# A ternary-weight feed-forward and attention kernel: the reciprocals moved to GpSimd, two buffers for the context rows, twice as many weight units turned by TensorE, and a new order at the start

### What does this kernel compute?

```python
def _bitlinear(x, w_latent):
    scale = clip(mean(abs(w_latent), axis=1, keepdims=True), 1e-05, None)
    tern = clip(round(w_latent / scale), -1.0, 1.0)
    return x @ (tern * scale).T
h = _bitlinear(x, w_fc) + gate * (x @ v.T @ fast_b.T @ u.T)   # hidden 4096, rank 16
r = maximum(h, 0.0)
ffn = _bitlinear(r * r, w_proj)

x = x + layernorm(attn(layernorm(x), Wq, Wk, Wv, Wo))         # 16 heads, 516 context rows
x = x + layernorm(ffn(layernorm(x)))
```

### Which lines change?

GpSimd computes the reciprocals `rthr` itself, as a power with exponent -1, where VectorE did it in `over`. The context rows get a second place, in the weight buffer `wsl[1]`, whose first weights are loaded only after the last rows are normalized. Of every four fc units two (n % 4 of 1 and 3) are turned by TensorE and copied by ScalarE, where one was. The thresholds of the first four units are made one at a time, each with its own turned and copied piece of u. x and u are loaded sooner in the queue, the rows of tile 1 are loaded and normalized earlier, two of its four turned rows are copied by VectorE instead of ScalarE, and from unit 30 to 34 relu and square come before the sums of absolute values. Cut to the changed lines and their neighbours:

```diff
-XROWS = {11: 0, 13: 1, 15: 2, 17: 3}
-BY_PE = [n for n in range(NFU) if n % 4 == 2]
+DONE = [n + 1 if n < GRP else GRP + n // GRP for n in range(NUNIT)]
+XROWS = {6: 0, 10: 1, 14: 2, 18: 3}
+BY_PE = [n for n in range(NFU) if n % 4 in (1, 3)]
+EVAC = {n: k + 1 for k, n in enumerate(BY_PE)}
 TURN_AT = [16 * len([m for m in range(n % 3, n + 1, 3) if m not in BY_PE])
...
-STATS = {25: 4, 26: 5, 27: 6, 28: 7}
+STATS = {12: 4, 16: 5, 20: 6, 24: 7}
...
+        utb = fcb[2][:].bitcast(BF16)
...
+        crow = [lrow[:], wsl[1][:].bitcast(F32)]
         yA = ctxT[:, 0:2 * D].bitcast(F32)
...
         d_out = [sem("d_out0"), sem("d_out1")]
-        d_row = sem("d_row")
+        d_row = [sem("d_row0"), sem("d_row1")]
         d_msk = sem("d_msk")
...
         g_us = sem("g_us")
-        v_rt = sem("v_rt")
         g_own = sem("g_own")
...
         a_xt = sem("a_xt")
+        v_xt = sem("v_xt")
         v_y = sem("v_y")
...
             wload(0)
+            sync.dma_start(us[:], t_u[:, :]).then_inc(d_us, 16)
             load(xs[1], 1, d_xs[1])
             wload(1)
-            wload(2)
             sync.dma_start(x0[0], t_x[256:384, :]).then_inc(d_x0[0], 16)
-            wload(3)
-            sync.dma_start(us[:], t_u[:, :]).then_inc(d_us, 16)
             sync.dma_start(x0[1], t_x[384:512, :]).then_inc(d_x0[1], 16)
-            for n in range(4, 7):
+            for n in range(2, 7):
                 wload(n)
...
-                if g > 0:
-                    gp.wait_ge(v_lnr, g)
-                gp.dma_start(lrow[0:GROWS[g], :],
+                if g > 1:
+                    gp.wait_ge(v_lnr, g - 1)
+                gp.dma_start(crow[g % 2][0:GROWS[g], :],
                              t_ctx[g * 128:g * 128 + GROWS[g], :]
-                             ).then_inc(d_row, 16)
+                             ).then_inc(d_row[g % 2], 16)
...
-            def group(g):
-                gp.wait_ge(a_abs, GRP * g + GRP)
-                c = slice(GRP * g, GRP * g + GRP)
+            def group(g, lo=0, n=GRP):
+                gp.wait_ge(a_abs, GRP * g + lo + n)
+                c = slice(GRP * g + lo, GRP * g + lo + n)
                 if g < NFU // GRP:
...
                                      ALU.mult).then_inc(g_thr, 1)
+                    settled(gp.tensor_tensor(rthr[:, c], thr[:, c],
+                                             cvec[:, 5:6].broadcast_to(
+                                                 (128, n)), ALU.pow))
                     if g > 1:
-                        gp.wait_ge(p_ut, g - 1)
-                    gp.wait_ge(v_rt, g + 1)
+                        gp.wait_ge(p_ut, DONE[GRP * (g - 2) + GRP - 1])
+                    at = (g % 2) * GRP + lo
                     gp.tensor_tensor(
-                        usd[:, (g % 2) * GRP * R:(g % 2 + 1) * GRP * R
+                        usd[:, at * R:(at + n) * R
                             ].rearrange("p (c r) -> p c r", r=R),
                         us3[:, c, :],
-                        rthr[:, c].unsqueeze(2).broadcast_to((128, GRP, R)),
+                        rthr[:, c].unsqueeze(2).broadcast_to((128, n, R)),
                         ALU.mult).then_inc(g_us, 1)
...
             gp.wait_ge(d_us, 16)
-            for g in range((NFU + NPU) // GRP):
+            gp.wait_ge(d_cv, 16)
+            for n in range(GRP):
+                group(0, n, 1)
+            for g in range(1, (NFU + NPU) // GRP):
                 group(g)
...
             rows(0)
+            rows(1)
             gp.dma_start(mask[:], t_mw[:, :]).then_inc(d_msk, 16)
             gp.dma_start(msB[:], t_ms[:, :]).then_inc(d_msk, 16)
-            rows(1)
             weights(0, piece(t_wk, 0))
-            rows(2)
+            for g in range(2, NG):
+                rows(g)
+            gp.wait_ge(v_lnr, NG)
             weights(1, piece(t_wq, 0))
-            for g in range(3, NG):
-                rows(g)
             for q in range(4):
...
                     te.wait_ge(v_lr, NFU)
-                if i == 2:
-                    te.wait_ge(a_ut, 1)
                 for dc in range(DCN):
...
                 if n in BY_PE:
-                    te.wait_ge(a_ev, n // 4 + 1)
+                    te.wait_ge(a_ev, EVAC[n])
                 else:
...
                 if j == 1:
-                    te.wait_ge(a_xt, 2 * NSUB)
+                    te.wait_ge(a_xt, NSUB + 2)
+                    te.wait_ge(v_xt, 2)
                     return
...
-                te.wait_ge(g_us, g + 1)
-                te.wait_ge(a_xt, NSUB if g > 0 else 2)
-                if g > 0:
-                    te.wait_ge(a_ut, g)
-                if g > 1:
-                    te.wait_ge(a_ev, g - 1)
+                te.wait_ge(g_us, DONE[GRP * g])
+                te.wait_ge(a_xt, NSUB)
+                te.wait_ge(a_ut, DONE[GRP * g - 1])
+                last = [m for m in BY_PE if m <= max(1, GRP * (g - 1))]
+                if last:
+                    te.wait_ge(a_ev, EVAC[last[-1]])
                 for k in range(GRP):
...
+            def ut_one(n):
+                te.wait_ge(g_us, n + 1)
+                te.transpose(utb[0:16, n * 128:n * 128 + 128],
+                             usd[:, n * R:n * R + R],
+                             identb[:]).then_inc(p_ut, 1)
...
                 c = ((g % 2) * GRP + k) * 128
-                te.wait_ge(a_ut, g + 1)
+                te.wait_ge(a_ut, DONE[n])
                 if n > 1:
...
                 te.wait_ge(v_ab, n + 1)
-                te.wait_ge(a_ut, min(n // GRP + 2, NFU // GRP))
+                te.wait_ge(a_ut, DONE[min(n + GRP if n > 1 else 3,
+                                          NFU - 1)])
+                if EVAC[n] > 1:
+                    te.wait_ge(a_ev, EVAC[n] - 1)
                 for blk in range(DCN):
...
                     te.wait_ge(d_idf, 16)
-                    te.wait_ge(a_rl, HCN)
+                    te.wait_ge(a_rl, HCN - 2)
                 if q == 4:
                     te.wait_ge(a_osc, 1)
-                te.wait_ge(g_thr, NFU // GRP + q + 1)
+                te.wait_ge(g_thr, DONE[NFU + GRP * q])
                 te.matmul(fcb[2][:, (q % 4) * 128:(q % 4) * 128 + 128],
...
             turn(0)
-            turn(1)
-            ut(0)
+            ut_one(0)
             te.wait_ge(a_g, 1)
             low_rank(0)
+            turn(1)
+            ut_one(1)
+            low_rank(1)
             turn(2)
-            low_rank(1)
             turn(3)
...
                 if n == 0:
+                    ut_one(2)
                     low_rank(2)
+                    ut_one(3)
                 if n == 1 or (n > 1 and n % GRP == 0 and n + 4 < NFU):
...
                     sc.wait_ge(v_r2, n - 1 - 3 * HCN // 2)
-                if j == 0 and hc % GRP == 0:
-                    sc.wait_ge(g_thr, hc // GRP + 1)
+                if j == 0 and (hc < GRP or hc % GRP == 0):
+                    sc.wait_ge(g_thr, DONE[hc])
                 sc.wait_ge(p_fc, n + 1)
...
-                sc.wait_ge(p_un, n // 4 + 1)
+                sc.wait_ge(p_un, EVAC[n])
                 sc.activation(sfc3[:, :, n * 128:n * 128 + 128],
...
                     sc.wait_ge(p_lr, 2 * GRP * (g - 1))
-                sc.wait_ge(p_ut, g + 1)
+                sc.wait_ge(p_ut, DONE[GRP * g])
                 sc.activation(uTs[0:16, (g % 2) * 512:(g % 2) * 512 + 512],
...
+            def ut_copy_one(n):
+                sc.wait_ge(p_ut, n + 1)
+                sc.activation(uTs[0:16, n * 128:n * 128 + 128],
+                              utb[0:16, n * 128:n * 128 + 128],
+                              AF.Copy).then_inc(a_ut, 1)
...
                           scale=gatef[0:16, 0:1]).then_inc(a_fbg, 1)
-            rstd1(1)
-            abssum(1)
-            turned(0)
-            abssum(2)
-            rstd1(2)
-            abssum(3)
-            turned(1)
             sc.wait_ge(p_g, 1)
...
                           scale=0.5).then_inc(a_g, 1)
-            ut_copy(0)
+            ut_copy_one(0)
+            rstd1(1)
+            turned(0)
+            abssum(1)
+            turned(1)
+            ut_copy_one(1)
+            rstd1(2)
+            abssum(2)
+            turned(2)
             rstd1(3)
-            turned(2)
+            abssum(3)
+            turned(3)
+            ut_copy_one(2)
+            ut_copy_one(3)
             abssum(4)
-            turned(3)
             abssum(5)
...
                 if n == HCN + 1:
-                    for i in range(NSUB, 2 * NSUB):
-                        turned(i)
+                    turned(NSUB)
+                    turned(NSUB + 1)
                 for hc in CHUNKS[n - 1] if n > 0 else ():
...
                     rstd1(STATS[n])
+                if HCN - 2 <= n < HCN + 3:
+                    relu(0, n - 3)
+                    square(0, n - 3)
                 for u in SUMS[n]:
...
                     out_scale(0)
-                if 3 <= n < HCN + 3:
+                if 3 <= n < HCN - 2:
```

(39 more changed lines are left out.)

### What does the profiler show before the change?

The page is one execution under the profiler, slowest core; times in us unless marked ns, Lnnn a source line. Parts: engine busy times, 40 slices in busy tenths (PEclk is TensorE's granted clock), DMA queues, the critical chain, the costliest instruction groups (busy, mean ns, idle before and its releaser), DMA issues.

```text
span 1081.7 us, 14983 instructions; the slowest of 8 cores (1075.2 to 1081.7 us)
## 1 busy us (share of the span) xinstructions
PE 1004.2 (93%) x4933; PEld 456.6 (42%) x4933; DVE 563.5 (52%) x819; ACT 362.6 (34%) x699; POOL 39.0 (4%) x97
## 2 busy tenths in 40 slices
PE   3789769999999789999999999999999999999997
PEld 1223234444444334544544444445444444444443
DVE  4878968735555443553445344634445354544333
ACT  4779787530003431134211341123301232013200
POOL 0001011000001000000000000000000000000000
PEclk9999889999999999999999999999999999999999
DMA  8899788923553214610445123622244301311011
GB/s 268 191 241 292 188 223 204 219 60 107 146 137 102 72 37 108 162 51 8 75 108 128 47 45 78 156 59 65 46 109 138 78 21 30 113 54 40 1 64 54
DMA packets 106367, 116.93 MB, mean 108 GB/s; under 512 B 82333, under 2 KB 82589, under 8 KB 106292
## 3 DMA queue, kind: packets, MB, share of 16 engines
q1 hardware_dynamic: 102324, 103.64, 36.9%
q0 software_dynamic: 3728, 12.25, 5.9%
q10 hardware_dynamic: 240, 0.07, 0.0%
HBM read 87.79 MB, written 17.31 MB: 97 GB/s over the span
## 4 chain that ended last, share of the span: by engine, by line
PE 78%; DMA 7%; DVE 6%; issue 5%; ACT 3%; SPq 1%; POOL 0%; DVEq 0%; ACTq 0%; POOLq 0%
PE pjp L642 37%; PE fcb L625 28%; PE pjp L625 2%; DMA lrow<-ctx 2%; DMA Sfc<-tern 1%; PE xp L788 1%; PE xp L642 1%; PE xp L751 1%; PE fcb L642 1%; ACT rpp L1019 1%; DVE below L1426 1%; DMA r<-x 1%; DMA stg<-wpj 1%; PE pt L625 1%; ACT absd L1059 1%
## 5 line engine op out<-in xcount | busy, mean ns | idle before, releaser
L625 PE MATMUL fcb<-xnT,Sfc 128*128 128x512 bf16 x1792 | 405.8, 383 | 17.0 <-DVE r L1402 14.4
L642 PE MATMUL pjp<-Spj,r 128*128 128x512 fp8e4 x1664 | 366.8, 380 | 1.7 <-DVE r2b L1402 1.7
L625 PEld LDWEIGHTS fcb<-xnT,Sfc 128*128 128x128 bf16 x1792 | 171.7, 99 | 234.0 <-issue 42.4
L1402 DVE TENSOR_TENSOR r<-fcb,rpp 128x512 bf16<-128x512 f32 x192 | 131.2, 689 | 225.4 <-ACT rpp L1019 225.3
L642 PEld LDWEIGHTS pjp<-Spj,r 128*128 128x128 bf16 x1664 | 161.0, 98 | 195.7 <-issue 7.2
L1019 ACT ACTIVATE rpp<-fcb,hsc 128x512 f32<-128x512 f32 x192 | 130.3, 686 | 209.1 <-PE fcb L625 199.4
L982 ACT ACTIVATE lv<-mv,cvecs 128x1 f32<-128x1 f32 x64 | 18.8, 293 | 288.4 <-DVE mv L1356 206.4
L1346 DVE TENSOR_TENSOR xy<-pjp,oscb 128x512 f32<-128x512 f32 x60 | 41.3, 688 | 133.0 <-PE pjp L642 133.0
L642 PE MATMUL pjp<-Spj,r2b 128*128 128x512 fp8e4 x256 | 55.4, 379 | 0.0
L1351 DVE BATCH_NORM_STATS2 s<-xy 128x6 f32<-128x512 f32 x64 | 44.4, 694 | 9.4 <-DVE xy L1346 6.1
L625 PE MATMUL pjp<-xnT,Sfc 128*128 128x512 bf16 x176 | 42.2, 392 | 0.0
(11 more groups left out here) (176 smaller groups left out, 681.2 us busy)
## 6 DMA issues: line engine op xcount, KB each, us to landing
xy<-x SPq DMA_DIRECT2D x31, 512.0 KB, 4.6
out<-xy SPq DMA_DIRECT2D x31, 512.0 KB, 3.0
xs<-x SPq DMA_DIRECT2D x25, 512.0 KB, 5.1
xy<-wfc SPq DMA_DIRECT2D x16, 512.0 KB, 5.9
xy<-wpj SPq DMA_DIRECT2D x16, 512.0 KB, 5.0
stg<-wfc SPq DMA_DIRECT2D x10, 512.0 KB, 6.4
stg<-wpj SPq DMA_DIRECT2D x8, 512.0 KB, 5.2
xs<-wpj SPq DMA_DIRECT2D x8, 512.0 KB, 5.1
```

Source lines behind the costliest of these rows:

```text
L625: mm = te.matmul(bank, s_fc[:, dci * HF + hc * 128:dci * HF + hc * 128 + 128], xnT[:, dci * TT:(dci + 1) * TT], start=(dci == 0), stop=(dc ...
L642: mm = te.matmul(dst, squares(j)[:, hc * TT + s * 128: hc * TT + s * 128 + 128], spj_even[:, hc // 2, hc % 2, half * 512:half * 512 + 512] ...
L1402: ve.tensor_tensor(squares(j)[:, hc * TT:(hc + 1) * TT], bank, rpp[n % 2][:], ALU.mult).then_inc(v_r2, 1)
```

### What were the times without the change?

| what | us |
| --- | --- |
| time, median of 3 runs | 1085.4 (1084.92 to 1088.9) |
| profiled execution | 1083.28, span of its slowest core 1081.7 |
| TensorE busy in the span | 1004.2 (93%) |
| VectorE, ScalarE, GpSimd busy | 563.5, 362.6, 39.0 |
| 0 to 40: TensorE busy | 14.92 |
| 80 to 100: TensorE, VectorE, ScalarE busy | 17.80, 16.95, 18.22 |
| 140 to 160: the same | 11.27, 12.76, 18.56 |
| 350 to 390: the same | 28.48, 19.76, 15.76 |

### What did the forecast say?

TensorE was taken as full on both sides of the context-row stretch, so savings there reach the end. The sum was 1085.4 - 11 (rows) - 3 (start) - 4 (fc end) = 1067.4 us; predicted 1067, between 1059 and 1077.

### Faster or slower?

New time over old: 0.9972, so close to no change.

The changed kernel takes 0.9972 of the time of before, with a 95% interval of 0.9961 to 0.9984: 3.0 us less of 1085.4, where 18 were forecast. Medians over all runs are 1083.12 us after and 1086.67 us before; they hold disturbed runs that the ratio leaves out. The profiled core spans 1081.1 us, 1081.7 before.

What follows compares the result with a forecast made beforehand.

Steps and rivals of the forecast that it cites:

- the context rows: From 340 to 400 us: two buffers land each load a step early, so about 11 of 12.4 us of waits vanish.
- the start: First units: thresholds one by one cut unit 0 about 7 us earlier and shorten TensorE's waits for scaled u; 3 us gain.
- the end of the fc units: End of the 32 fc units: relief of ScalarE and loads, set against added copies and transposes, gains 4 us net.
- The turned units: Fc units: eight more turned by TensorE add 8.2 us of copies on ScalarE and 8 x 0.62 us on TensorE.
- relief elsewhere: Fc stage: two copies of 1.02 us leave ScalarE, relu precedes sums, eight DMA transposes disappear; 4 us net after added copies.
- my premise: Fc units: the eight DMA transposes that disappear relieve loads ScalarE waits for; part of the 4 us net, no own size.
- My strongest way to the other side: Quantizing stage: 8.2 us copies and 5 us transposes all exposed, GpSimd's power eats the start's gain; near 1088 us, slower 0.02.
- the condition: Start: the first hidden chunk still comes behind unit 7's sum, so 3 us was counted although unit 0 is cut 7 us earlier.
- The reciprocals: Later groups: VectorE's reciprocal and one round trip between the engines go away, worth little more.
- The wait before the output scales: End of the 32 fc units: TensorE waited 8.7 us for ScalarE's relu; output scales would wait for less, within 4 us net.

Runs made afterwards that it cites:

- one unit in four: The changed kernel with one fc unit in four (n % 4 of 2) turned by TensorE, as before the change; 0.9923 of the time of before.
- the idle passes: The changed kernel with one fc unit in four turned by TensorE, plus eight ScalarE activations that nobody waits for; 1.0001 of the time of before.
- the old start: The changed kernel with the loads, first group of four thresholds and orders of turns, sums and cuts of before; 0.9962 of the time of before.

### Why was the prediction wrong?

**The outcome in short.** I forecast 18 us of gain, 11 from the context rows, 3 from the start and 4 from the end of the fc units, and measured 3.0. A second place for the context rows saves 8.3 us, but the rest of the change brings TensorE to its steady stage, the second halves of tile 1's projection, 7.4 us later. Taking back the eight more units that TensorE turns gave 5.4 us at that mark, and taking back the new start 2.6; both together gave 8.6 us, and everything else is worth 1.25. So the kernel takes 0.9972 of before. The main cause is the turned units, and their price is paid on ScalarE's ordered list of work, as far as the runs show.

**The context rows: right, with a quarter less than forecast.** With two buffers each load would be a step early, and I forecast 11 us of the 12.4 us that TensorE waited for squares. Averaged over 8 cores the stretch from tile 1's second halves to the first key matmul went from 160.4 to 152.1 us, and the row places alone, on the kernel before, gave 0.9918. What stays is not the load. The chain of waits of the changed kernel there, without its pieces under 0.2 us:

```profile
363.92 0.68 DVE ast L1485
364.60 0.60 DVE ast L1486
365.30 0.22 DVE amv L1487
365.60 0.30 ACT alv L1005
366.31 0.69 issue
367.01 0.69 ACT rpp L1042
367.79 0.70 DVE r L1446
368.62 1.89 PE fcb L635 x8
```

The statistics on VectorE (0.68, 0.60 and 0.22 us) and the logarithm and exponential on ScalarE stand in front of a relu and its square, and TensorE's next chunk waits behind that square. Each of the six steps still costs TensorE up to 0.9 us, 3.4 us in all between 340 and 400 us on this core, where it had been 12.4. I had taken the wait behind the load to vanish with it, but the chain shows a second one behind it.

**The turned units: the step that failed.** The prediction listed the price itself, eight copies of 1.02 us on ScalarE, and then set it against relief elsewhere (fewer DMA transposes, two copies moved to VectorE, relu before the sums) for a net gain of 4 us in this stage. That term failed: the turned units cost 5.4 us at the mark, already net of the DMA transposes that they spare, and the rest of the relief came to 1.25. With the eight units given back to the DMA transpose alone, the kernel ran at 0.9923, 5.3 us faster than the changed one. With eight ScalarE passes of about the same length that nobody waits for put in their stead, it ran at 1.0001, 8.5 us slower again. So added work on ScalarE is enough to bring such a loss. The likely way, read from the program's waits, is that each pass delays the sum of the next unit, that the thresholds, those the cut and the low-rank term, and those TensorE's chunk. I had set ScalarE's 18.2 busy of 20 us beside the copies as its worst and let the rest of the stage pass as room. But ScalarE's idle time was not filled by the added work: its waits between 39 and 180 us come to 21.4 us before, 21.2 in the changed kernel, 22.7 with one unit in four and 20.8 with the idle passes (mean of 8 cores). An engine that runs in program order, and waits in the middle of it for its partners, keeps those waits, and the stage grows longer instead. My strongest way to the other side, in which the copies and transposes are all exposed, had the sign of this term right; I gave a slower kernel 0.02 and one within 0.5% 0.05. The Trainium skill, "TensorE: Matmul & The Clock Gate", section "PE-mode transpose", says that such a transpose ends in PSUM and so needs a copy behind it; the trace agrees, 16 copies of 1.015 us in the changed kernel.

The eight turned units cost three us less than the eight idle passes, and why is open. That the DMA transposes which go away with them relieve ScalarE's loads was my premise, and the rows do not bear it out. ScalarE's waits for loads of fc units, from 39 us on, fell from 8.2 us before to 1.0 in the changed kernel on the profiled cores; but with one unit in four they are 3.2, and with the idle passes, which take no DMA transpose away, 0.3. A ScalarE that comes later finds its load landed in either case. The turned units bring waits of their own: ScalarE waited 15.4 us for TensorE's transposes in the changed kernel and 8.3 with one unit in four, and TensorE waited 6.5 us for the turned u, which shares the bank `pt` with the turned units. How the 5.4 us divide among copies, transposes and the shared bank was not tried.

**The start: the wrong sign.** With thresholds made one by one and the first loads sooner I forecast 3 us of gain. Unit 0 is cut 6.9 us earlier, as I said, but unit 4 is cut 4.7 us later. The timeline of the changed kernel on ScalarE and GpSimd:

```profile
25.14 1.02 ACT L1022 ACTIVATE xnT<-pt 128x1024 bf16<-128x1024 bf16 x1 [1.88 <-PE pt L598]
...
30.62 0.27 ACT L1103 ACTIVATE uTs<-fcb 16x128 bf16<-16x128 bf16 x1 [0.61 <-PE fcb L693]
...
32.45 0.27 ACT L1103 ACTIVATE uTs<-fcb 16x128 bf16<-16x128 bf16 x1 [1.55 <-PE fcb L693]
32.62 1.04 ACT L1082 ACTIVATE absd<-stg 128x1024 fp8e4<-128x1024 f32 x1
...
37.63 0.24 POOL L517 TENSOR_SCALAR thr<-wsum 128x4 f32<-128x4 f32 x1 [7.35 <-ACT absd L1082]
```

And GpSimd before, the same thresholds:

```profile
33.91 0.56 POOL L512 TENSOR_SCALAR thr<-wsum 128x4 f32<-128x4 f32 x1 [12.23 <-ACT absd L1059]
```

I had named the condition, that the first chunk comes behind unit 7's sum, and then not followed it. Four small copies of u (one stood there before), and the copy of the last turned rows of x, which stood behind it before, are now in ScalarE's order ahead of the sum of unit 4, which starts at 32.6 us (26.3 before). The thresholds of group 1 come at 37.6 instead of 33.9 us. Speeding up the first of many passes does nothing when the last of them gates the next group. With the old start put back alone, unit 4 was cut 2.3 us earlier and tile 1's second halves began 2.6 us earlier; with the old start and one unit in four together 8.6 us. The other 2.4 us of unit 4's lag do not come from this order; the power of the first group, which no run took back, is one candidate.

**The reciprocals: right.** GpSimd's power takes 1.04 us for a group, once 2.02, where VectorE's reciprocal took 0.18 and the way to it 0.7. Put back on VectorE for groups 1 to 7, the kernel took 0.9982 of before (0.9957 to 1.0008), no faster than with the power. The power of the first four units was never put back.

**The wait before the output scales: right in place, worth little.** I had counted on TensorE's wait of 8.7 us for the last relu. It is gone, but waits of 2.7, 2.0 and 1.5 us for relu, turned rows and squares stand before the chunks that follow. And the cut of unit 31 and that of unit 47 are 8.1 and 7.7 us late alike, with the wait of before between them: its end brought next to nothing forward, so it looks to have been slack. Relu ahead of the sums was not tried by itself. With both costs undone, everything else in this stage was worth 1.25 us at that mark.

**The clock.** TensorE's granted clock on the profiled core was 0.74 between 60 and 80 us after the change and 0.98 before. It fell after the engine had waited 2.80 us for `usd`:

```profile
63.01 1.90 PE L635 MATMUL fcb<-xnT,Sfc 128*128 128x512 bf16 x8
67.71 0.38 PE L686 MATMUL pt<-identb,usd 128*16 128x128 bf16 x4 [2.80 <-POOL usd L529]
68.02 1.03 PE L705 MATMUL pjp<-gfold,uTs 16*128 16x512 bf16 x2
69.06 1.01 PE L723 MATMUL pt<-identb,tern 128*128 128x128 bf16 x8
69.86 3.62 PE L635 MATMUL fcb<-xnT,Sfc 128*128 128x512 bf16 x8
73.42 1.03 PE L705 MATMUL xp<-gfold,uTs 16*128 16x512 bf16 x2
74.38 3.59 PE L635 MATMUL fcb<-xnT,Sfc 128*128 128x512 bf16 x8
```

Two chunks took 3.6 us where 1.90 is usual, which are the clock's two levels, 1.2 and 2.4 GHz. The Trainium skill, "TensorE: Matmul & The Clock Gate", section "What's actually happening", has these two levels and a fall after idling, and the trace agrees.

The clock is not what the changed kernel lost. Between 52 and 240 us TensorE was at the lower level for 15.4 us in the changed kernel and for 23.0 before (mean of 8 cores), and the mean granted clock over the span went from 0.982 to 0.989 up to 0.986 to 0.994. Nor does the lag follow the stretch shown: averaged over the cores it is 10.7 us at unit 14, still grows to 14.7 at unit 24, and is down to 8.1 at unit 31. Between these last two the kernel before has the statistics of tile 1's four pieces of rows (units 25 to 28), which the changed kernel has behind it by then; that they explain the fall is likely but not tried by itself.

**What stays open.** The profiled executions differ by 1.0 us in the mean of the cores' spans (1078.2 and 1077.2), and the first key matmul by 0.9; the timed ratio says 3.0 us (1.7 to 4.2). Two us of the result are thus in no row that was read. The same holds for the other kernels: all but the one with the old start alone (0.6) gain 1.9 to 2.9 us more on the kernel before by the ratio than by the spans. That points to the one profiled execution of the kernel before, which took 1083.28 us where the median is 1085.4. It bears on every difference from the kernel before, so its 7.4 us can be too large and the 1.25 us of the rest too small by up to some 2 us; differences between two changed kernels do not rest on it. Why the turned units cost three us less than the idle passes is open too.

### What carries over to other kernels?

In a stage where several engines hand one unit round in a ring, count the passes of each engine in its program order, and do not take the idle time of the engine in front of every unit's first step as room: here ScalarE was idle for some 21 of 141 us, and 8.4 us of added work still lengthened the kernel by 8.5. Adding a few us of work that nobody waits for measures that directly; look at the clock beside it. And when a group is split so that its first member comes sooner, look up when the last one comes, because the next group waits for that one.

### What was unexpected in the hardware?

A power of a 128 x 4 tile took 1.04 us on GpSimd, and in one case 2.02, a 128 x 1 one 0.57, where the other operations there on 128 x 4 mostly took 0.20 to 0.24. Eight extra ScalarE passes of 1.05 us, without a consumer, lengthened the kernel by 8.5 us, give or take 3.5, although that engine sat idle for 10.3 us waiting for TensorE between 39 and 150 us; ScalarE's waits stayed at 21 us in sum, and TensorE was at the lower clock level for 8 us more.
